# Criss-cross attention over four images: V stored once for two of them, x added in other pieces, head parts interleaved, feed slots renumbered

## What was changed

Images 1 and 2 store V only in the form for row reading; their column feeds read that same scratch, with the image row as the partition and 8 separate pieces of 512 bytes for each partition instead of one of 4 KB. Image 0 and image 3 still store both forms. The x pieces grow from 512 KB to 1 MB (8 for each quarter instead of 16): two quarters are issued in the projection, half of the third between the copies of the stage of scores and the rest behind them, and all of the fourth but its first piece after the stacked shifts have come in. The head parts, 9 instructions in a row on VectorE in the middle of a chunk, become 12 that are issued one after each of 12 steps. The feed slots are numbered so that the two in the weights' place are the ones used by the feeds fifth and sixth from the end of a chunk, and not by the last two.

```diff
@@ -258,13 +258,29 @@
             X_FEEDS += [("x", 0, u), ("v", 0, u)]
         ROWS_BEGUN = V_FEEDS.index(("v", 0, 0)) + FEED + 1
 
+        def twice(b):
+
+            return b in (0, NB - 1)
+
+        def v_stores(b):
+
+            return 16 + 16 * NI * sum(1 + twice(b0) for b0 in range(b))
+
         def feeds(b):
 
             return V_FEEDS if b < NB - 1 else X_FEEDS
 
+        def feed_slot(at):
+
+            return (at + IN_W + 2) % FEED
+
+        def slot_uses(b, t):
+
+            return [at for at in range(len(feeds(b))) if feed_slot(at) == t]
+
         def feed_uses(b, t):
 
-            return len(range(t, len(feeds(b)), FEED))
+            return len(slot_uses(b, t))
 
         BANK_ALL = BANK_PROJ + BANK_SCORE + BANK_ATT
 
...
@@ -272,7 +288,8 @@
         x_chunk = x.rearrange("b (k p) h w -> b k p h w", p=P)
         out_chunk = out.rearrange("b (k p) h w -> b k p h w", p=P)
         x_rows, out_rows = (a.rearrange("b (k p) h w -> b k p (h w)", p=P) for a in (x, out))
-        PIECE = H * W // UNITS
+        PIECE = 2048
+        PIECES = H * W // PIECE
 
         by_row = (q_pair, k_high, k_low)
 
...
@@ -308,8 +325,9 @@
         def wait_feed(eng, b, c, kind, d, u):
 
             at = feeds(b).index((kind, d, u))
-            t = at % FEED
-            eng.wait_ge(feed_in[t], 16 * (b * KC * feed_uses(0, t) + c * feed_uses(b, t) + at // FEED + 1))
+            t = feed_slot(at)
+            eng.wait_ge(feed_in[t], 16 * (b * KC * feed_uses(0, t) + c * feed_uses(b, t)
+                                          + slot_uses(b, t).index(at) + 1))
             return t
 
         def unit_pair(d, u):
...
@@ -397,7 +415,7 @@
                         sp.dma_start(l_stack[d][part * BLK:(part + 1) * BLK],
                                      l_dram[d][part].rearrange("(k h) w -> h k w", h=BLK)).then_inc(stack_in[d], 16)
                 for s in range(NS):
-                    sp.wait_ge(v_stored[s], 32 * NI * (b + 1) + 32)
+                    sp.wait_ge(v_stored[s], v_stores(b + 1))
                 sp.wait_ge(logit_done, (b * 2 + 1) * UNITS)
                 stand(sp, "sp")
                 def fill(c, turn):
...
@@ -408,9 +426,9 @@
 
                         if turn and at == ROWS_BEGUN:
                             x_heads(b + 1)
-                        t = at % FEED
+                        t = feed_slot(at)
                         ago = 0 if at >= FEED else 1
-                        kind0, d0, u0 = order[at - FEED] if not ago else order[t + (feed_uses(b, t) - 1) * FEED]
+                        kind0, d0, u0 = order[at - FEED] if not ago else order[slot_uses(b, t)[-1]]
                         last0 = u0 * PER + PER - 1
                         if ago and isinstance(c, int) and c == 0:
                             pass
...
@@ -420,18 +438,22 @@
                             sp.wait_ge(x_added, (c - ago) * NG + last0 + 1)
                         rows = slice(u * FR, (u + 1) * FR)
                         if kind == "v":
+                            into = v_feed[t].rearrange("p r t c -> p (r t c)")
                             if d == 0:
                                 src = v_rows_dram[lanes_at(c, 1), :, rows].rearrange("a w r n -> (a w) r n")
+                            elif twice(b):
+                                src = v_dram[:, lanes_at(c, 1), :, rows].rearrange("g a r w n -> g (a r) (w n)")
                             else:
-                                src = v_dram[:, lanes_at(c, 1), :, rows].rearrange("g a r w n -> g (a r) (w n)")
-                            sp.dma_start(v_feed[t].rearrange("p r t c -> p (r t c)"), src).then_inc(feed_in[t], 16)
+                                into = v_feed[t].rearrange("p r t c -> p r (t c)")
+                                src = v_rows_dram[lanes_at(c, 1), rows, 0:H].rearrange("a w h n -> h (a w) n")
+                            sp.dma_start(into, src).then_inc(feed_in[t], 16)
                         else:
                             sp.dma_start(x_feed[t].rearrange("p (r w) -> p r w", r=FR),
                                          x_chunk[b][c][:, rows, :]).then_inc(feed_in[t], 16)
 
                     if turn:
                         for t in range(IN_W):
-                            kind, d, u = order[t + (feed_uses(b, t) - 1) * FEED]
+                            kind, d, u = order[slot_uses(b, t)[-1]]
                             last = u * PER + PER - 1
                             sp.wait_ge(att_done[last % S], step_done(m, d, last))
                         weights()
...
@@ -480,21 +502,23 @@
                     pool.dma_start(out_rows[b - 1][k][:, cut], x_rows[b - 1][k][:, cut],
                                    accum_op=ALU.add).then_inc(residual_in[k], 16)
 
-                def pair(j, q):
+                def pair(j, q, k):
                     for s in range(NS):
                         group(j, q, s)
                     if b > 0:
-                        residual(0, j * 2 + q)
+                        residual(k, j * 2 + q - k * PIECES)
 
                 group(0, 0, 1)
                 if b > 0:
                     for s in range(S):
                         pool.wait_ge(acc_out[s], STORED * b * KC + 16)
                     residual(0, 0)
-                pair(0, 1)
-                with pool.Fori(1, NI // 2) as j:
-                    for q in range(2):
-                        pair(j, q)
+                pair(0, 1, 0)
+                assert NI == 2 * PIECES
+                for k in range(2):
+                    with pool.Fori(max(k * NI // 4, 1), (k + 1) * NI // 4) as j:
+                        for q in range(2):
+                            pair(j, q, k)
 
 
                 pool.wait_ge(qk_ready, (b + 1) * NG)
...
@@ -506,12 +530,15 @@
                     nc.gpsimd.tensor_copy(k_low_cols[n],
                                           k_low_pairs[:, :, n * UR // 2:(n + 1) * UR // 2, :].rearrange("p h j e -> p j h e")
                                           ).then_inc(k_low_ready, 1)
-                    if b > 0:
-                        residual(1, n)
+                    if b > 0 and n % 4 == 3:
+                        residual(2, n // 4)
                 if b > 0:
-                    for k in range(2, KC):
-                        for f in range(UNITS):
-                            residual(k, f)
+                    for f in range(UNITS // 4, PIECES):
+                        residual(2, f)
+                    residual(3, 0)
+                    pool.wait_ge(stack_in[1], (b + 1) * 3 * 16)
+                    for f in range(1, PIECES):
+                        residual(3, f)
 
                 def chunk(c):
                     for s in range(S):
...
@@ -531,7 +558,7 @@
                 pool.sem_inc(parts_ready[s], 1)
             per_image(pool, image)
             for k in range(KC):
-                pool.wait_ge(residual_in[k], 16 * UNITS * (NB - 1))
+                pool.wait_ge(residual_in[k], 16 * PIECES * (NB - 1))
 
 
         @block.tensor
...
@@ -717,7 +744,7 @@
             act.dma_start(bv_s, bv).then_inc(const_in, 16)
             act.dma_start(b32[:, t + P + BLK:t + P + BLK + P], ident).then_inc(const_in, 16)
             for s in range(NS):
-                act.sem_inc(v_stored[s], 32)
+                act.sem_inc(v_stored[s], 16)
                 act.sem_inc(p_free[s], 1)
             for s in range(S):
                 act.sem_inc(acc_out[s], 16)
...
@@ -754,8 +781,9 @@
                     rows = lanes_at((i * NS + s) * R, R)
                     act.dma_start(v_rows_dram[:, :, rows].rearrange("k w r n -> w k (r n)"),
                                   v_tile[s].rearrange("p k r t c -> p k (r t c)")).then_inc(v_stored[s], 16)
-                    act.dma_start(v_dram[lanes_at(i * NS + s, 1)].rearrange("g k r w c -> w (g k r) c"),
-                                  v_tile[s].rearrange("p k r t c -> p (k r) (t c)")).then_inc(v_stored[s], 16)
+                    if twice(b):
+                        act.dma_start(v_dram[lanes_at(i * NS + s, 1)].rearrange("g k r w c -> w (g k r) c"),
+                                      v_tile[s].rearrange("p k r t c -> p (k r) (t c)")).then_inc(v_stored[s], 16)
 
                 def groups(i, first):
                     n = b * NI + i
...
@@ -768,7 +796,7 @@
                                              ).then_inc(qk_wide_ready, 1)
                         if before:
                             store(*before)
-                        act.wait_ge(v_stored[s], 32 * n + 32)
+                        act.wait_ge(v_stored[s], 16 * (1 + twice(b)) * i + v_stores(b))
                         for r in range(R):
                             act.wait_ge(v_done, V_AHEAD + g * R + r + 1)
                             nc.scalar.activation(v_tile[s][:, :, r, 0, :],
...
@@ -812,7 +840,7 @@
 
 
                 for s in range(NS):
-                    act.wait_ge(v_stored[s], 32 * NI * (b + 1) + 32)
+                    act.wait_ge(v_stored[s], v_stores(b + 1))
```

(49 more changed lines are left out.)

## What the kernel has to compute

```python
# x: (4, 512, 128, 128) float32; Wq, Wk: (64, 512); Wv: (512, 512)
def criss_cross(q, k, v):
    e_row = einsum('bchw,bchi->bihw', q, k)
    e_col = einsum('bchw,bcjw->bjhw', q, k)       # its diagonal (j == h) is set to -inf
    attn = softmax(concatenate([e_row, e_col], axis=1), axis=1)
    a_row, a_col = attn[:, :w], attn[:, w:]
    return einsum('bihw,bchi->bchw', a_row, v) + einsum('bjhw,bcjw->bchw', a_col, v)

g = group_norm(x)                                # 32 groups of 16 channels, no affine part
q, k, v = Wq g + bq, Wk g + bk, Wv g + bv        # 1x1 convolutions
out = x + criss_cross(q, k, v)
```

## Baseline

| what | value |
|---|---|
| median of 3 runs | 3680.32 us (3680.14 to 3689.33) |
| the profiled execution's own time | 3689.48 us |
| its span | 3687.9 us |
| mean granted TensorE clock | 0.913 of full speed |
| TensorE matmul busy | 2946.6 us (80%) |
| VectorE busy | 2067.1 us (56%) |
| GpSimd busy | 1885.8 us (51%) |
| ScalarE busy | 1275.9 us (35%) |
| DMA moved | 1085.44 MB, mean 294 GB/s |

### Its profile

How to read it: one execution, slowest core, us unless ns; L and a number is a source line. 1 busy time by engine, 2 the same in 40 slices (tenths; PEclk the granted TensorE clock), 3 DMA queues, 4 the chain that set the end, 5 groups by cost and what they waited for, 6 DMA issues and landing times.

```text
span 3687.9 us, 72461 instructions
## 1 busy us (share of the span) xinstructions
PE 2946.6 (80%) x25884; PEld 1948.8 (53%) x25884; DVE 2067.1 (56%) x3144; ACT 1275.9 (35%) x3168; POOL 1885.8 (51%) x1876
## 2 busy tenths in 40 slices
PE   0799997876899995866699997767779999673666
PEld 0344446776444445766544444656744444573555
DVE  8666668623666667523366668732345555852222
ACT  0233336632233335622233333633313333460222
POOL 0699981000599983100189996210049999314444
PEclk9999997998999996989799998788989999686788
DMA  9789970699899997899899998799978887789999
GB/s 378 277 304 320 306 260 28 244 394 402 313 324 340 329 296 145 237 350 396 338 310 339 329 335 225 158 287 378 385 269 261 247 258 224 159 198 307 371 383 369
DMA packets 560298, 1085.44 MB, mean 294 GB/s; under 512 B 31648, under 2 KB 294816, under 8 KB 559520
## 3 DMA queue, kind: packets, MB, share of 16 engines
q1 hardware_dynamic: 162864, 579.92, 42.0%
q10 hardware_dynamic: 369648, 402.97, 30.7%
q0 software_dynamic: 27648, 100.68, 15.4%
HBM read 678.71 MB, written 505.41 MB: 321 GB/s over the span
## 4 chain that ended last, share of the span: by engine, by line
PE 61%; DMA 18%; issue 6%; DVE 6%; POOL 3%; ACT 2%; SPq 0%; ACTq 0%; POOLq 0%; DVEq 0%
PE banks L550 56%; DMA region_w<-v_rows_scratch 7%; DMA feed_tiles<-v_rows_scratch 5%; DMA out_dram<-region_c 3%; DVE region_b L1024 2%; PE banks L575 2%; DMA region_w<-v_scratch 1%; POOL out_dram L480 1%; DMA feed_tiles<-x_dram 1%; DVE region_c L1042 1%; POOL region_c L523 1%; DVE region_a L1106 1%; ACT region_c L826 1%; ACT region_a L824 1%; PE banks L637 1%
## 5 line engine op out<-in xcount | busy, mean ns | idle before, releaser
L550 PE MATMUL banks<-region_w,region_b 128*128 128x512 f16 x6144 | 1404.4, 379 | 0.0
L550 PEld LDWEIGHTS banks<-region_w,region_b 128*128 128x128 f16 x6144 | 595.6, 98 | 710.5 <-issue 29.8
L1123 DVE SCALAR_TENSOR_TENSOR region_c<-banks,region_c 128x512 f32<-128x512 f32 x512 | 344.8, 691 | 780.1 <-PE banks L550 311.8
L550 PE MATMUL banks<-region_b,region_w 128*128 128x128 f16 (+1 forms) x3840 | 528.7, 300 | 117.1 <-DMA region_w<-v_scratch 58.9
L466 POOL TENSOR_SCALAR region_b<-region_b,vectors 128x512 f16<-128x512 f32 x240 | 182.4, 772 | 857.2 <-DMA region_b<-x_dram 706.5
L774 ACT ACTIVATE region_b<-banks 128x512 f16<-128x512 f32 x512 | 304.2, 599 | 813.4 <-PE banks L550 721.9
L994 DVE SCALAR_TENSOR_TENSOR region_b<-banks,region_b 128x512 f16<-128x512 f32 x512 | 352.5, 689 | 406.3 <-ACT region_b L774 402.0
L480 POOL DMA_DIRECT2D out_dram<-x_dram x192 | 169.1, 984 | 608.9 <-issue 536.5
L550 PEld LDWEIGHTS banks<-region_b,region_w 128*128 128x128 f16 x3840 | 310.8, 106 | 309.1 <-issue 113.1
L550 PE MATMUL banks<-region_a,feed_tiles 128*128 128x128 f16 x3936 | 282.9, 238 | 231.9 <-DMA feed_tiles<-v_rows_scratch 181.8
L550 PEld LDWEIGHTS banks<-region_a,feed_tiles 128*128 128x128 f16 x3936 | 259.6, 108 | 251.2 <-DMA feed_tiles<-v_rows_scratch 152.5
(11 more groups left out here) (123 smaller groups left out, 4128.0 us busy)
## 6 DMA issues: line engine op xcount, KB each, us to landing
region_b<-x_dram SPq DMA_DIRECT2D x156, 1024.0 KB, 8.5
v_rows_scratch<-region_b ACTq DMA_DIRECT2D x128, 1024.0 KB, 7.2
v_scratch<-region_b ACTq DMA_DIRECT2D x128, 1024.0 KB, 9.7
out_dram<-region_c ACTq DMA_DIRECT2D x256, 512.0 KB, 9.4
out_dram<-x_dram POOLq DMA_DIRECT2D x192, 512.0 KB, 8.6
feed_tiles<-v_rows_scratch SPq DMA_DIRECT2D x164, 512.0 KB, 8.8
feed_tiles<-v_scratch SPq DMA_DIRECT2D x160, 512.0 KB, 7.1
feed_tiles<-x_dram SPq DMA_DIRECT2D x64, 1024.0 KB, 8.7
```

Of the source, the lines that this page charges most:

```text
L550: last = pe.matmul(dst, left[a](k), right[c](k), start=(at == 0), stop=(at == len(passes) - 1))
L1123: nc.vector.scalar_tensor_tensor(out=part, in0=bank4[:, s].rearrange("p (r n) -> p r n", r=R), scalar=ATT_DOWN, in1=part, op0=ALU.mult, op ...
```

## Measured

New time over old: 0.9668, so faster.

The changed kernel takes 3561.88 us (median of 4 runs, 3557.19 to 3565.18); the kernel before, run beside it, took 3682.61 us. The ratio is 0.9668, with a 95% interval of 0.9649 to 0.9687: 3.3% faster, about 121 us. The prediction was 3595 us, with a range from 3525 to 3670 us.

What follows compares the result with a forecast made beforehand. The prediction took TensorE to bound the projection and the DMA engines to bound undisturbed attention chunks. Its terms summed as 3680 - 75 - 15 - 35 + 40 = 3595 us, with a range from 3525 to 3670 us.

Steps and rivals of the forecast that it cites:

- Storing less V gains nothing by itself, it only makes room: Projection: TensorE is busy for all of its 417 us, so storing less V by itself gains no time.
- x out of the first chunks, counted at 75 of 93 us: First attention chunks: x additions run into them; moving 8.4 MB more per image into the projection saves 75 us.
- 30 had been assumed: Last image's first attention chunk: 30 us too much assumed, beside 63 us together in the two measured stretches.
- 15 us from fewer stops of GpSimd among its copies: Between GpSimd's copies: fewer x pieces save an estimated 15 us over three images.
- 35 us at the image borders, for the waits for the weights and behind the head parts: Three image borders: waits for weights (8.2 us) and behind VectorE's head parts (8.0 us) mostly go, saving 35 us.
- 40 us for the column feeds in 512-byte pieces: Attention of two images: column feeds, 33.5 MB each, in 512-byte pieces in a DMA-bound stage add 40 us in all.
- the 15 us (55 against 40): Queue that wrote V: 55 against 40 engine-us per MB for 512-byte pieces, 30 us an image, perhaps half that.
- The forecast's case for a slower kernel, twice the engine time: Eight chunks: reading 512-byte pieces costs twice the engine time, 168 us against 125 gained, ending at 3723 us; slower 0.12.

## Review

### Why the prediction was right, and where it missed

The kernel became 3.3% faster, 3682.6 to 3561.9 us, mainly because the additions of x in DRAM no longer run into the shift loads and the first attention chunk of the next image; the head parts of VectorE, spread over 12 steps, gave about 26 us besides. For the whole gain two parts of the diff had to come together. With the x additions put back as they were, and V still stored once, the kernel took 3687.4 us, the time of the kernel before (ratio 1.0002); with V stored twice everywhere and the new x additions, it took 3628.9 us; with both changed, 3561.9 us. The first attention chunks of images 1 to 3 went from 88.4, 89.5 and 125.3 us to 66.7, 67.4 and 83.5 us, 86 us in all.

- *Storing less V gains nothing by itself, it only makes room.* Right. The projection is bound by TensorE, and with the old x additions its DMA share just fell to 0.73. No kernel had the single store as its only change; the one with the old x additions had the new head parts too, and the 24 us that its last chunks were shorter were lost again in its first chunks, 22 us longer. The room was needed: with V stored twice, the border and projection of images 1 and 2 took 478 and 480 us, against 440 us, and TensorE idled in them.
- *x out of the first chunks, counted at 75 of 93 us.* Right in direction, and too small. The chunks alone gave 86 us: 44 in images 1 and 2, and 42 in image 3, where 30 had been assumed without a row. There the prediction had only x on the DMA engines in mind, and 25.5 us were a wait of another kind: the last image has its x added on chip by GpSimd, which began these adds only after it had issued the last x piece of the image before, at 3358.9 us of the trace and 66 us into attention; VectorE waited 68.0 us for them, and TensorE 25.5 us for VectorE. In the changed kernel that wait is gone. The prediction also left out the shift loads: six small DMAs for each image, in the middle of the probabilities, on which TensorE waited 29.3 us in all before and 9.9 us after; the probabilities of images 1 to 3 fell by 21 us. With only a quarter of x moved into the projection, the kernel took 3620.1 us, and the loss was at these loads: the stage of probabilities took 87 us, against 66 to 68 us. So the moved quarter is worth 58 us. The other 67 us between this kernel and the one with the old x additions belong to the larger pieces, the wait for the shifts and the order together; these were not run apart. The traces suggest how the piece size works: in none of them were there over three x pieces under way, and with three under way GpSimd issued the next only when the last of them had landed, always with 1 MB pieces and in 27 of 33 cases with 512 KB (in the changed kernel three issued from 1399.4 us had landed at 1417.0 us, and the next went out at 1417.3 us). Behind the projection of image 1, in the kernel with the old x additions, 33 further pieces of 512 KB followed the one issued at 1401.4 us in 143.5 us, 8.7 us for every 1024 KB; in the kernel with only a quarter moved, 20 pieces of 1024 KB followed the one at 1399.9 us in 129.7 us, 6.5 us each.
- *15 us from fewer stops of GpSimd among its copies.* Wrong; the scores of images 1 to 3 went from 215.1 to 213.8 us. GpSimd did get through its copies sooner, but while it did, with three x pieces issued among them, one copy of VectorE, 0.73 us by itself, took 13.8 us, and TensorE began the scores 17 us after the projection and not 4 us. With no x piece among these copies the two engines took turns, the scores took 63.0 us and not 71.3, and the kernel, at 3559.9 us, was no faster, since the pieces then delayed the shift loads. The Trainium skill, page "SBUF — State Buffer", section "SBUF: two separate sides", says that GpSimd shares a pair of ports with VectorE instructions in a two-port mode under an exclusive lock, which whoever starts first holds for its whole instruction. The 13.8 us agree that the one blocks the other; that these copies run in a two-port mode no run shows. That VectorE was passed over through twelve copies of GpSimd, but took turns with it where GpSimd issued no DMA, is what the traces add; how the issues bring it about stays open.
- *35 us at the image borders, for the waits for the weights and behind the head parts.* Half wrong. The head parts, one after each step, were worth 26 us, near the 24.4 us of TensorE's three waits behind them: with them in one block the kernel took 3588.2 us. Loading the weights earlier, through the new feed slots, was worth nothing: with the slots as before the kernel took 3561.5 us. The wait of 8.2 us for the weights was real, but beneath it lay another: ScalarE starts an image only when the last output stores have landed (948.9 us in the trace, with attention over at 936.6 us), so TensorE now pauses 8.7 us after 48 matmuls instead.
- *40 us for the column feeds in 512-byte pieces.* The sign was right, the size double: with the 4 KB pieces back, the eight chunks of images 1 and 2 were 21.5 us shorter. On the queue that carries the feeds, the busy time of the engines per MB went from 0.420 x 16 x 3687.9 / 579.92 = 42.7 to 0.449 x 16 x 3563.6 / 579.92 = 44.1 us; put on the 67.1 MB that changed their form, it is 12 us more per MB, a quarter to a third. That is near the 15 us (55 against 40) that the prediction took from the queue that wrote V. What it had too large was how much of it lies on the path: 12 x 67.1 / 16 = 50 us of all 16 engines by this estimate, and 21.5 us of time. The forecast's case for a slower kernel, twice the engine time, did not come. The Trainium skill, page "DMA: Bandwidth & Descriptors", section "Specifications", gives 512 bytes as the least transfer for line rate. The trace differs: at 512 bytes the extra is still some 30% of engine time, and the measurement decides.

In sum the forecast time was 33 us too high. The first chunks and the shift loads gave about 107 us and not 75, and in that the column feeds are already paid for in two first chunks (5.1 and 7.5 us); in the other six chunks they cost 8.9 us, so 9 us and not 40 are still to be set against it. On the other side stand 15 us for GpSimd that never came, and 9 of the 35 us at the borders. These four make 39 us; small shifts in other stages take up the rest. That the time came out well within the range owes something to errors of opposite sign.

### What to carry to other kernels

Bytes taken off DMA engines that are not the limit of their stage are worth only what is moved into the room; look for the transfer of another stage that can take it, and move both at once. Before a wait is shortened, look at what its engine and its partners would wait for next: a wait for weights lay on top of one for stores, and with fewer DMA issues among GpSimd's copies, but still some, VectorE no longer got in between them. An engine that issues a backlog of DMAs in order also holds up its own later work: here GpSimd's adds for the last image came 66 us into attention. Small loads on a critical chain should not find a backlog of large accumulating DMAs ahead of them: hold the backlog back until they have landed.

### What the runs showed of the hardware that was not expected

- A VectorE copy of 128x512 int32 took 13.8 us, against 0.73 us, beside twelve GpSimd copies with DMA issues among them, in images 1, 2 and 3 alike (13.82, 13.81 and 13.83 us). GpSimd's records start 0.98 us apart and overlap there, while they are 1.5 us apart where the engines take turns.
- At most three accumulating DMAs of GpSimd were under way at a time, at 512 KB as at 1 MB. Two kernels moved x at 8.7 us for every 1024 KB in the small pieces and at 6.5 us in the large ones; they differ in the order of the pieces too, so the size alone is not shown to be the cause.
- The DMA share of the projection was 0.97 both where V stored twice and a quarter of x fitted into it (438.5 us with the border in image 1) and where V stored twice and half of x did not (478.4 us with the border): the share says that the engines are full, not how far beyond full the demand is. The granted clock of that stretch was 0.96 instead of 1.00, with idle time of TensorE between its matmuls.
